# Moving the steps of a software pipeline to other slots, in a fused Mamba, attention and mixture-of-experts kernel

## The chip, the core and the metric

One core of a Trainium2 chip. The engines are TensorE (PE in the profile; its weight loads are PEld), VectorE (DVE), ScalarE (ACT), GpSimd (POOL) and SyncE (SP, which here only starts transfers). Each runs its own queue in order and waits on semaphores. The metric is the device time of one execution in microseconds.

## The reference

The input is 32 sequences of 512 tokens of 256 features in fp32. Cut to what matters:

```python
def block(x):                                   # per sequence
    m = mamba(x)                                # below
    h = layernorm(m + x)
    q = gelu(l2norm(h @ q_w.T + q_b)); k = l2norm(h @ k_w.T + k_b)
    G = (l2norm(q @ w_g, axis=1) * q).sum(1)    # one vector for the sequence
    hs = ((G * k) @ proj_w.T + proj_b) * layernorm(h) @ fl_w.T + fl_b
    h2 = layernorm(hs + h)
    return layernorm(gelu(h2 @ d1_w.T + d1_b) @ d2_w.T + d2_b + h2)

def mamba(x):                                   # 512 channels, 16 states
    u, res = split(x @ in_proj_w.T)
    u = silu(causal_conv4(u))
    dt, B, C = split(u @ x_proj_w.T)
    delta = softplus(dt @ dt_proj_w.T + dt_b)
    h[t] = exp(delta[t] * A) * h[t-1] + delta[t] * B[t] * u[t]    # the recurrence, over t
    y[t] = sum_n h[t, :, n] * C[t, n] + D_skip * u[t]
    return (y * silu(res)) @ out_proj_w.T
```

The block's input is layer-normalised, its output o is layer-normalised again and added to the residual x; the sum is layer-normalised and goes to a top-2 mixture of 8 experts (relu, 512 inner features, capacity 2048 rows each), whose weighted outputs are added, normalised and added to the residual once more.

## The kernel before, in words

Three phases follow one another: the attention phase (Mamba and all of `block`, and the routing of tokens to experts), the expert phase and the combine phase. The change is in the attention phase alone.

A sequence goes through four stages. **pre** normalises x, makes u, g (silu of res), B and C (stored to DRAM and read back as rows spread over all partitions) and delta. **scan** is the recurrence. **post** makes everything from the output projection to the product with d1 and its gelu. **late** is d2, the last norms, the routing and the scatter of the tokens to the experts' rows in DRAM. While sequence b is in scan, b+1 is in pre, b-1 in post and b-2 in late. The loop body holds two sequences, so its back edge comes after every second one.

The scan has NU = 32 steps k: channel group c = k // 8 (128 channels each) and a pair of states. For each k

- ACT makes `dA` (two exponentials, L761; two buffers, so step k+1 waits for scan k-1),
- DVE makes `drive` = du x B row (L1128) and runs SCAN(k) (L1155) into one of four `st` buffers; SCAN(k) waits for PE's add k-4,
- POOL multiplies by the C row, times_c(k) (L543),
- PE adds the result into the bank `y` with two identity products, add(k) (L939). The first add of a channel group stands behind a product with `d_diag` (L936), which waits for the gate of the group before; there is one `y` bank,
- DVE closes a channel group with gate c: u = y x g (L1134). Gate 3 stands at the start of the next sequence's scan, ahead of SCAN(0).
- SP loads the B row and the C row of step k+2 (L375): B rows have two buffers (a load waits for drive k), C rows four (it waits for times_c(k-2)).

Around these the other three stages are laid out by hand. Time is counted in 96 slots, three per k, and every engine has, for every stage, a list `at` with the slot of each of its steps. `run_slots` writes an engine's program slot by slot: first the scan's own part of the slot, then the steps of gates, late, post and pre that are due:

```python
for slot in range(SLOTS * NU):
    if parts is not None:
        parts[slot % SLOTS](slot // SLOTS)
    for stage in stages:
        stage.run_to(slot)
```

So a slot says only where in its own engine's queue a step stands; when it runs depends on the waits. Slot 3k is the load of the rows of k+2 on SP and the first exponential of k+1 on ACT; slot 3k+1 the second exponential, SCAN(k) on DVE and times_c(k-1) on POOL; slot 3k+2 drive(k+1) on DVE and add(k-2) on PE.

The steps that the diff moves, in the order of each list:

- SP: pre: load xin, store xn_rows, zeros to token_rows, store B and C, their first four row loads, load h. post: (nothing but for the last sequence), load x_res, which first waits until the x1 store has landed. late: store x1 (L445), wait until the eight scatters have landed (L448).
- POOL: pre: mean, scale of x; rest0, rest2, log1p0, log1p2 (parts of softplus). post: h scale, h_g, h_b, q scale, hi scale, li_g, li, G, k, h_fl, t_li, s scale. late: s_g, s_b, f scale, o scale, x1, mean and scale of n, and the eight scatters (L633).
- ACT: pre: x sum, x squares, x_normed, xT, four taps, silu u with g0, g1, g2, g3, xd, z0 to z3, abs, exp, exp, the two m, ln, first exponentials of the next scan. post: h_normed, hT, q squares, kT, k squares, li, gelu q, G with proj_g, tT, s_normed, sT, and the gelus of d1_0 to d1_7 in four pairs. late: o_normed, n sum, n squares, n_normed, nT, e2 with den.
- PE: pre: xT, u0 to u3, g0 to g3, xd, dt0 to dt3. post: m0 to m3 (output projection), hT, q (two), k (two), ssk, G, hs (two), tT, fl (two), sT, d1_0 to d1_7. late: d2 (four tiles, each in two halves), nT, dots, cum. dt3 waits for z1, d1_j from j = 4 on for gelu j-4.
- DVE: pre: the convolution (two steps for each of four groups), delta0, delta2, drive(0). gates 0 to 2. post: gate 3, h statistics (L1084) and their aggregation (L1090), q_sum, hi statistics and aggregation, qw, qw2, ssg, t, s statistics and aggregation. late: f statistics (on `stat_late`) and aggregation, f_g, f_normed, o statistics and aggregation, dots to asg (four steps), cum, idx.

The tables of ACT's functions are switched by ACT_TABLE_LOAD when the next function is not in the one at hand.

Of the kernel before, what the change touches and what calls it, by code (L numbers as in the profile page):

```python
# [110 lines left out]
def attention_phase(nc, t, env, sem):  # L111
# [14 lines left out]
    with ExitStack() as ctx:  # L126
# [231 lines left out]
        def _(sp):  # L358
# [19 lines left out]
            def pre(b, par):  # L378
                at = iter((0, 32, 33, 85, 90, 90))
                yield next(at)  # L380
                if not isinstance(b, int) or b > 0:
                    sp.wait_ge(*pre_pe.at("xT", b - 1))
                    sp.sem_inc(carried_sp, 1)
                    sp.wait_ge(xn_stored, 16 * b)
                    sp.sem_inc(carried_sp, 1)
                    sp.wait_ge(*pre_pool.at("log1p2", b - 1))
                    sp.sem_inc(carried_sp, 1)
                    sp.dma_start(xin[:, :, :], x_v[b]).then_inc(x_loaded, 16)
                yield next(at)
                sp.wait_ge(*pre_act.at("x_normed", b))  # L390
                sp.sem_inc(carried_sp, 1)
                sp.wait_ge(*post_dve.at("h_stats", b - 2))
                sp.sem_inc(carried_sp, 1)
                sp.dma_start(xn_v[par], xin[:, :, :]).then_inc(xn_stored, 16)
                yield next(at)
                if isinstance(b, int) and b == 0:
                    sp.dma_start(yr_dram[NTOK:NTOK + P, :], zeros[:, 0:D]).then_inc(token_rows_zeroed, 16)
                zero_row = zeros[:, 0:D].unsqueeze(1).to_broadcast([P, TT, D])
                sp.dma_start(yr_v[b], zero_row).then_inc(token_rows_zeroed, 16)
                yield next(at)  # L400
                sp.wait_ge(*pre_act.at("xd", b))
                sp.dma_start(bc_dram[par], xd[R:NX, :]).then_inc(xd_stored, 16)
                yield next(at)
                sp.wait_ge(xd_stored, 16 * (b + 1))
                sp.sem_inc(carried_sp, 1)
                for k in range(2):
                    for half in range(2):
                        load_rows(b, par, k, half)
                yield next(at)
                if not isinstance(b, int) or b > 0:  # L410
                    load_h(b - 1, 1 - par)
# [16 lines left out]
            def post(b, par, more):  # L428
                at = iter((1, 68))
                yield next(at)  # L430
# [9 lines left out]
            def late(b):  # L440
                at = iter((35, 52))
                yield next(at)
# [12 lines left out]
        def _(pool):  # L455
# [61 lines left out]
            def pre(b, par):  # L517
                at = iter((12, 13, 76, 80, 85, 90))
                yield next(at)
# [44 lines left out]
            def post(b, par, more):  # L564
                at = iter((18, 27, 31, 38, 38, 38, 42, 54, 54, 54, 61, 73))
                yield next(at)
# [35 lines left out]
            def late(b):  # L602
                at = iter((9, 9, 21, 23, 26, 29, 31, 43, 44, 44, 44, 45, 45, 50, 51))
                yield next(at)
# [36 lines left out]
        def _(act):  # L641
# [37 lines left out]
            def pre(b, par):  # L679
                at = iter((6, 17, 17, 21, 21, 27, 39, 41, 44, 44, 46, 49, 50, 57, 61, 62, 69, 69, 70, 73, 73, 80, 82, 95))  # L680
                def junk(tile):
# [96 lines left out]
            def post(b, par, more):  # L778
                at = iter((19, 24, 30, 32, 36, 40, 42, 55, 64, 74, 76, 85, 95, 95, 95))
                yield next(at)  # L780
# [56 lines left out]
            def late(b):  # L837
                at = iter((26, 30, 31, 32, 34, 40))
                yield next(at)
# [25 lines left out]
        def _(pe):  # L865
# [22 lines left out]
            def pre(b, par):  # L888
                at = iter((17, 19, 26, 32, 42, 43, 46, 47, 47, 48, 48, 54, 63, 63))
                yield next(at)  # L890
# [58 lines left out]
            def post(b, par, more):  # L949
                at = iter((2, 3, 9, 10, 24, 26, 26, 29, 31, 43, 48, 55, 57, 64, 65, 67, 79, 80, 84, 84, 89, 89, 92, 92, 92))  # L950
                for tile in range(TT):
# [79 lines left out]
            def late(b):  # L1031
                at = iter((2, 11, 11, 11, 16, 16, 16, 16, 34, 35, 41))
                for tile in range(TT):
# [40 lines left out]
        def _(dve):  # L1074
# [18 lines left out]
            def pre(b, par):  # L1093
                at = iter((27, 31, 34, 35, 39, 40, 40, 42, 95, 95, 95))
                for c in range(KI):
# [41 lines left out]
            def gates(b, par):  # L1137
                at = iter((33, 56, 75))
                for c in range(KI - 1):
                    yield next(at)  # L1140
                    if isinstance(b, int) and b == 0 and c == 0:
                        dve.wait_ge(post_weights_in, 16 * len(POST_IN))
                    gate(b, par, c)
# [23 lines left out]
            def post(b, par, more):  # L1167
                at = iter((0, 11, 14, 30, 36, 37, 44, 46, 54, 61, 71, 72))
                yield next(at)
# [40 lines left out]
            def late(b):  # L1210
                at = iter((21, 21, 22, 23, 23, 23, 38, 38, 38, 38, 43, 43))
                yield next(at)
# [474 lines left out]
```

## Time and profile before

| | |
|---|---|
| time, median of 3 runs | 6070.74 us (6067.43 to 6075.07) |
| the profiled execution's own time | 6070.74 us |
| its span | 6069.0 us |
| busy in the span | PE 88%, DVE 82%, POOL 73%, ACT 63% |
| first SCAN of sequence 14, of 15 | 2322.48 us, 2482.42 us |
| first work of the expert phase on PE, first row of the combine phase on DVE | 5448.8 us, 5953.8 us |

The span runs from the program's first to its last instruction; the rest of the time lies around it. In the rows a line is that of the kernel, a name the tile written and the tiles read; "x8" are eight instructions in one row; what stands in brackets is the time that the engine idled before the row and what ended it. An instruction of PE is issued before the one ahead has ended, so a group of PE is costed by the distance between the starts of two rows, not by its length. The ends of matmuls are modelled.

### The profile page before, as it was taken

To read this page: it belongs to the slowest core of one execution; us is meant where nothing else is said; L and a number is where in the kernel's file an instruction comes from. 1 tells how busy PE (TensorE), PEld (TensorE's weight loads), DVE (VectorE), ACT (ScalarE), POOL (GpSimd) and SP (SyncE) were. 2 spreads that over 40 slices of the span, in tenths; PEclk is the share of its full clock that TensorE was granted. 3 is DMA by queue.
4 is the path that set the end of the run, shared out by engine and by line. 5 is a ranking of instruction groups with operands and counts; after the bars stand their busy time and mean duration, and the time that the engine had idled before them with its cause. 6 is when DMAs were issued, how large, how long until landed. Compare 5 with 4: busy or idle time off the path is not lost. (4 is left out here: it accounts for less than half of the span.)

```text
span 6069.0 us, 72804 instructions
## 1 busy us (share of the span) xinstructions
PE 5334.4 (88%) x17664; PEld 3041.6 (50%) x17664; DVE 4956.8 (82%) x6467; ACT 3842.3 (63%) x6494; POOL 4421.3 (73%) x3005
## 2 busy tenths in 40 slices
PE   5799999999999999999999999999999998749991
PEld 2355555545555555555555545555555555436660
DVE  5899899999989999998998999999999998612226
ACT  5577777777776767776776777777667766411114
POOL 3678777877887777778877887877777777524446
PEclk7899999999999999999999999999999999869995
DMA  7877777776666766766666666666666666305556
GB/s 231 287 259 243 232 235 241 241 232 230 233 233 230 237 227 229 242 233 233 233 224 231 233 226 224 229 225 228 227 221 225 233 231 219 122 28 125 119 119 229
DMA packets 486082, 1316.53 MB, mean 217 GB/s; under 512 B 54687, under 2 KB 194976, under 8 KB 485552
## 3 DMA queue, kind: packets, MB, share of 16 engines
q1 hardware_dynamic: 441424, 1242.65, 61.4%
q0 software_dynamic: 30720, 34.17, 3.1%
q10 hardware_dynamic: 13408, 34.08, 1.5%
q14 instruction: 373, 3.06, 0.2%
q8 instruction: 157, 2.57, 0.2%
HBM read 1189.94 MB, written 138.02 MB: 219 GB/s over the span
## 5 line engine op out<-in xcount | busy, mean ns | idle before, releaser
L543 POOL TENSOR_TENSOR st<-st,C_rows 128x1024 f32<-128x1024 f32 x1024 | 2448.5, 2402 | 423.6 <-DVE st L1155 422.6
L1155 DVE TENSOR_TENSOR_SCAN st<-dA,drive 128x1024 f32<-128x1024 f32 x1024 | 2335.8, 2281 | 182.2 <-PE y L939 114.0
L939 PE MATMUL y<-st,ident 128*128 128x512 f32 x4096 | 1918.4, 603 | 66.4 <-POOL st L543 64.0
L761 ACT ACTIVATE dA<-delta,a_neg 128x511 f32<-128x511 f32 x2048 | 1372.6, 713 | 529.5 <-DVE st L1155 500.3
L1128 DVE TENSOR_TENSOR drive<-du,B_rows 128x1024 f32<-128x1024 f32 x1024 | 1260.2, 1231 | 149.0 <-DMA B_rows<-bc_rows 57.0
L939 PEld LDWEIGHTS y<-st,ident 128*128 128x128 f32 x4096 | 772.6, 194 | 985.8 <-issue 810.2
L908 PE MATMUL pre_bank<-e_abs,in_w 128*128 128x512 f32 x1024 | 507.0, 624 | 86.9 <-ACT e_abs L698 38.3
L1039 PE MATMUL post_bank<-d_w,gT 128*128 128x256 f32 x2048 | 469.3, 380 | 17.7 <-issue 17.0
L1039 PEld LDWEIGHTS post_bank<-d_w,gT 128*128 128x128 f32 x2048 | 388.0, 190 | 114.7 <-issue 65.0
L1456 POOL DMA_INDIRECT token_rows<-O,dest_i x128 | 197.7, 1545 | 306.9 <-DVE O L1503 222.8
L633 POOL DMA_INDIRECT expert_in<-tb,idx x256 | 266.6, 1041 | 156.6 <-issue 78.0
L908 PEld LDWEIGHTS pre_bank<-e_abs,in_w 128*128 128x128 f32 x1024 | 189.1, 195 | 305.2 <-issue 162.0
L761 ACT ACT_TABLE_LOAD x217 | 278.4, 1283 | 82.8 <-DVE delta L1110 79.3
L1105 DVE SCALAR_TENSOR_TENSOR u<-pre_bank,conv_w,u 128x511 f32<-128x511 f32 (+2 forms) x384 | 281.0, 739 | 10.9 <-ACT u L706 6.0
L1027 PE MATMUL pre_bank<-F,d_w 128*128 128x512 f32 x512 | 238.2, 598 | 27.2 <-ACT gT L834 27.2
L723 ACT ACTIVATE delta<-pre_bank,dt_b 128x512 f32<-128x512 f32 x128 | 86.2, 674 | 261.3 <-PE pre_bank L923 261.3
L882 PE MATMUL pre_bank<-out_w,u 128*128 128x256 f32 x1024 | 243.2, 380 | 3.0 <-DVE u L1134 2.7
L1027 PE MATMUL post_bank<-F,d_w 128*128 128x512 f32 x512 | 242.8, 598 | 1.5 <-ACT F L827 1.5
L1439 ACT ACTIVATE I<-bank 128x512 f32<-128x512 f32 x64 | 38.2, 597 | 315.2 <-PE bank L1406 315.2
L882 PE MATMUL post_bank<-F,gT 128*128 128x256 f32 x512 | 154.8, 456 | 87.6 <-ACT F L815 87.6
L1406 PE MATMUL bank<-XT,w 128*128 128x512 f32 x512 | 226.9, 596 | 5.4 <-ACT XT L1431 5.4
L1416 PE MATMUL bank<-w,I 128*128 128x256 f32 x1024 | 228.6, 381 | 3.3 <-issue 3.3
(214 smaller groups left out, 8301.9 us busy)
## 6 DMA issues: line engine op xcount, KB each, us to landing
B_rows<-bc_rows SPq DMA_DIRECT2D x1024, 512.0 KB, 3.9
C_rows<-bc_rows SPq DMA_DIRECT2D x1024, 512.0 KB, 5.0
expert_in<-zeros ACTq DMA_DIRECT2D x22, 768.0 KB, 6.2
X<-expert_in SPq DMA_DIRECT2D x32, 528.0 KB, 4.9
xin<-in_x SPq DMA_DIRECT2D x32, 512.0 KB, 6.4
xn_rows<-xin SPq DMA_DIRECT2D x32, 512.0 KB, 5.0
token_rows<-zeros SPq DMA_DIRECT2D x32, 512.0 KB, 8.0
h<-xn_rows SPq DMA_DIRECT2D x32, 512.0 KB, 6.5
```

The lines of the kernel that those rows point to most:

```text
L543: pool.tensor_tensor(tile[:, :, :], tile[:, :, :], bc[1][k % ROWS[1]][:, :, :], ALU.mult)\
L633: pool.indirect_dma_start(out=xe_dram, out_offset=bass.IndirectOffsetOnAxis(ap=idx[:, tile, choice:choice + 1], axis=0), in_=tb_wide[:, ti ...
L761: return act.activation(dA[k % 2][:, j, 1:L], delta[par][:, c, 1:L], ACT.Exp, scale=a_neg[:, c, n:n + 1])
L882: last = pe.matmul(dst, srcT[:, c, tile * P:(tile + 1) * P], w[:, c, :], start=c == 0, stop=residual is None and c == K - 1)
L908: last = pe.matmul(RB[m % 2][:, :], in_w[:, c, m * P:(m + 1) * P], xT[:, c, :], start=c == 0, stop=c == KD - 1)
L939: last = pe.matmul(Y[:, :], ident[:, :], st[k % RING][:, j, :], start=False, stop=pair == CU - 1 and j == 1)
L1027: last = pe.matmul(FB[j % 4][:, :], d1_w[:, c, j * P:(j + 1) * P], F[:, c, :], start=c == 0, stop=c == KD - 1)
L1039: last = pe.matmul(PB[tile // 2][:, (tile % 2) * D:(tile % 2 + 1) * D], gT[:, c, tile * P:(tile + 1) * P], d2_w[:, c, :], start=c == 0, st ...
L1105: dve.scalar_tensor_tensor(late, RB[c % 2][:, 0:L - 1 - j], conv_w[:, c, 2 - j:3 - j], late, ALU.mult, ALU.add).then_inc(pre_dve.did(f"con ...
L1128: dve.tensor_tensor(DR[:, :, :], DU[:, :].unsqueeze(1).to_broadcast([P, 2, L]), bc[0][k % ROWS[0]][:, :, :], ALU.mult).then_inc(scan_in.di ...
L1155: dve.tensor_tensor_scan(st[k % RING][:, :, :].rearrange("p a l -> p (a l)"), dA[k % 2][:, :, :].rearrange("p a l -> p (a l)"), DR[:, :, : ...
L1416: last = pe.matmul(OB[tile // 2][:, (tile % 2) * D:(tile % 2 + 1) * D], I[n % 2][:, c, tile * P:(tile + 1) * P], w2[e][:, c, :], start=c = ...
```

## The change

Only the lists `at` change. No instruction is added or removed, and no buffer. An entry is a slot, in the order of the steps above.

```diff
--- before.py
+++ after.py
@@ -376,7 +376,7 @@
             def pre(b, par):
-                at = iter((0, 32, 33, 85, 90, 90))
+                at = iter((0, 24, 80, 83, 90, 90))
@@ -426,7 +426,7 @@
             def post(b, par, more):
-                at = iter((1, 68))
+                at = iter((0, 59))
@@ -438,7 +438,7 @@
             def late(b):
-                at = iter((35, 52))
+                at = iter((55, 57))
@@ -515,7 +515,7 @@
             def pre(b, par):
-                at = iter((12, 13, 76, 80, 85, 90))
+                at = iter((6, 18, 77, 85, 94, 95))
@@ -562,7 +562,7 @@
             def post(b, par, more):
-                at = iter((18, 27, 31, 38, 38, 38, 42, 54, 54, 54, 61, 73))
+                at = iter((16, 30, 32, 37, 42, 45, 45, 54, 54, 59, 69, 82))
@@ -600,7 +600,7 @@
             def late(b):
-                at = iter((9, 9, 21, 23, 26, 29, 31, 43, 44, 44, 44, 45, 45, 50, 51))
+                at = iter((4, 6, 24, 26, 30, 32, 34, 46, 47, 47, 47, 50, 50, 50, 50))
@@ -677,7 +677,7 @@
             def pre(b, par):
-                at = iter((6, 17, 17, 21, 21, 27, 39, 41, 44, 44, 46, 49, 50, 57, 61, 62, 69, 69, 70, 73, 73, 80, 82, 95))
+                at = iter((7, 12, 18, 23, 24, 24, 37, 40, 47, 47, 47, 49, 57, 57, 64, 66, 66, 66, 66, 67, 76, 77, 91, 95))
                 def junk(tile):
@@ -776,7 +776,7 @@
             def post(b, par, more):
-                at = iter((19, 24, 30, 32, 36, 40, 42, 55, 64, 74, 76, 85, 95, 95, 95))
+                at = iter((21, 24, 32, 35, 36, 39, 46, 60, 73, 82, 84, 95, 95, 95, 95))
@@ -835,7 +835,7 @@
             def late(b):
-                at = iter((26, 30, 31, 32, 34, 40))
+                at = iter((25, 27, 33, 38, 40, 45))
@@ -886,7 +886,7 @@
             def pre(b, par):
-                at = iter((17, 19, 26, 32, 42, 43, 46, 47, 47, 48, 48, 54, 63, 63))
+                at = iter((17, 21, 23, 33, 42, 43, 44, 49, 49, 52, 53, 60, 61, 61))
@@ -947,7 +947,7 @@
             def post(b, par, more):
-                at = iter((2, 3, 9, 10, 24, 26, 26, 29, 31, 43, 48, 55, 57, 64, 65, 67, 79, 80, 84, 84, 89, 89, 92, 92, 92))
+                at = iter((0, 3, 3, 3, 25, 29, 29, 36, 37, 45, 50, 59, 60, 74, 76, 77, 88, 90, 90, 92, 93, 95, 95, 95, 95))
@@ -1029,7 +1029,7 @@
             def late(b):
-                at = iter((2, 11, 11, 11, 16, 16, 16, 16, 34, 35, 41))
+                at = iter((0, 4, 9, 11, 11, 11, 16, 16, 42, 43, 45))
@@ -1091,7 +1091,7 @@
             def pre(b, par):
-                at = iter((27, 31, 34, 35, 39, 40, 40, 42, 95, 95, 95))
+                at = iter((27, 28, 36, 37, 40, 42, 43, 44, 95, 95, 95))
@@ -1135,7 +1135,7 @@
             def gates(b, par):
-                at = iter((33, 56, 75))
+                at = iter((25, 56, 79))
@@ -1165,7 +1165,7 @@
             def post(b, par, more):
-                at = iter((0, 11, 14, 30, 36, 37, 44, 46, 54, 61, 71, 72))
+                at = iter((0, 15, 15, 29, 34, 38, 46, 46, 52, 64, 79, 79))
@@ -1208,7 +1208,7 @@
             def late(b):
-                at = iter((21, 21, 22, 23, 23, 23, 38, 38, 38, 38, 43, 43))
+                at = iter((20, 21, 22, 22, 23, 24, 44, 45, 45, 45, 46, 46))
```

## Rows read from the trace of the kernel before

**Rows 1.** Timeline of DVE (start us, us, ...): gate 2 (L1134), f statistics (L1084).
```profile
402.20 1.43 DVE L1084 BATCH_NORM_STATS2 stat_late<-post_bank 128x6 f32<-128x256 f32 x4 [2.27 <-PE post_bank L1044]
...
2449.54 0.68 DVE L1134 TENSOR_TENSOR u<-y,g 128x512 f32<-128x512 f32 x1
...
2511.57 1.43 DVE L1084 BATCH_NORM_STATS2 stat_late<-post_bank 128x6 f32<-128x256 f32 x4 [2.05 <-PE post_bank L1044]
...
2609.73 0.68 DVE L1134 TENSOR_TENSOR u<-y,g 128x512 f32<-128x512 f32 x1
...
2673.36 1.42 DVE L1084 BATCH_NORM_STATS2 stat_late<-post_bank 128x6 f32<-128x256 f32 x4 [1.68 <-PE post_bank L1044]
...
4950.48 1.42 DVE L1084 BATCH_NORM_STATS2 stat_late<-post_bank 128x6 f32<-128x256 f32 x4 [2.04 <-PE post_bank L1044]
```

**Rows 2.** Timeline of DVE: two scans with one drive between them.
```profile
2432.52 2.29 DVE L1155 TENSOR_TENSOR_SCAN st<-dA,drive 128x1024 f32<-128x1024 f32 x1
...
2436.23 2.29 DVE L1155 TENSOR_TENSOR_SCAN st<-dA,drive 128x1024 f32<-128x1024 f32 x1
```

**Rows 3.** Windows view, from gate 2's end to the next f statistics.
```profile
core 0: us, PE busy (x) PEld busy (x) DVE busy (x) ACT busy (x) POOL busy (x), PEclk, DMA share, GB/s
2450.22:2511.57 61.35, 60.25 (x201) 37.35 (x202) 56.26 (x41) 42.72 (x71) 48.21 (x28) 1.00 0.79 262
```

**Rows 4.** Waits from 320 to 5210 us (total us, times, longest).
```profile
DVE st L1155 <- PE y L939: 101.2, 56, 6.8
...
DVE drive L1128 <- DMA B_rows<-bc_rows: 53.4, 39, 3.0
```

**Rows 5.** Waits of SP's queue, whole span.
```profile
SPq L448 <- DMA expert_in<-tb,idx: 232.4, 32, 38.4
```

**Rows 6.** Timeline of PE, from sT to the last d2 tile.
```profile
2450.23 1.09 PE L874 MATMUL post_bank<-ident,tb 128*128 128x128 f32 x8 [0.91 <-ACT tb L662]
2451.16 1.02 PE L936 MATMUL y<-u,d_diag 128*128 128x512 f32 x2
2452.02 1.88 PE L939 MATMUL y<-st,ident 128*128 128x512 f32 x4
2453.73 1.88 PE L1027 MATMUL post_bank<-F,d_w 128*128 128x512 f32 x4
...
2482.92 1.89 PE L882 MATMUL pre_bank<-out_w,u 128*128 128x256 f32 x8
...
2485.07 1.89 PE L882 MATMUL pre_bank<-out_w,u 128*128 128x256 f32 x8
...
2503.60 3.62 PE L1039 MATMUL post_bank<-d_w,gT 128*128 128x256 f32 x16
...
2507.49 3.62 PE L1039 MATMUL post_bank<-d_w,gT 128*128 128x256 f32 x16
2510.94 0.59 PE L1044 MATMUL post_bank<-tb,ident 128*128 128x256 f32 x2
```

**Rows 7.** Timeline of ACT: a table load and silu u.
```profile
2400.54 1.28 ACT L710 ACT_TABLE_LOAD   x1
2401.83 1.91 ACT L710 ACTIVATE u<-u 128x2048 f32<-128x2048 f32 x1
```

**Rows 8.** Timeline of POOL: a scatter, times_c(16), times_c(31).
```profile
2404.51 0.97 POOL L633 DMA_INDIRECT expert_in<-tb,idx  x1 [0.30 <-issue]
...
2418.11 2.37 POOL L543 TENSOR_TENSOR st<-st,C_rows 128x1024 f32<-128x1024 f32 x1
...
2475.34 3.25 POOL L543 TENSOR_TENSOR st<-st,C_rows 128x1024 f32<-128x1024 f32 x1 [1.13 <-DVE st L1155]
```

**Rows 9.** DMA issues (KB each, median us to landing).
```profile
B_rows<-bc_rows SPq DMA_DIRECT2D x1024, 512.0 KB, 3.9
...
xn_rows<-xin SPq DMA_DIRECT2D x32, 512.0 KB, 5.0
...
x_res<-in_x SPq DMA_DIRECT2D x32, 512.0 KB, 6.9
x_rows<-x_res SPq DMA_DIRECT2D x32, 512.0 KB, 8.4
```

## The prediction

> **What bounds the kernel now.** Nothing is added to the kernel and nothing taken out: only the slots move at which an engine's queue reaches its steps. So the profile is read for one thing, which waits on the engine that carries the recurrence end last. I took the start of the f statistics (line 1084 on `stat_late`, once in a sequence) as a mark: from the one at 402.20 to the one at 4950.48 us lie 28 sequences, so a sequence takes 162.4 us [rows 1]. VectorE (DVE) runs 32 scans and 32 drives in it; where nothing disturbs them a pair takes 3.71 us (from 2432.52 to 2436.23) [rows 2].
>
> I cut the sequence at gate 2, the third line-1134 product. **Stretch A** goes from the end of gate 2 to the next f statistics: 2450.22 to 2511.57 is 61.4 us, and 2610.41 to 2673.36, over the loop's back edge, 63.0 us; mean 62.2. **Stretch B** is the rest, 162.4 - 62.2 = 100.3 us [rows 1]. In A TensorE (PE) is busy 60.3 of 61.4 us, DVE 56.3 [rows 3]: PE is the bound of A, and the f statistics wait 2.05 us for its last product there [rows 1]. In B DVE is the bound, but for two waits: scans that wait for `y` adds (101.2 us over some 30 sequences; `st` has four buffers, so scan k waits for add k-4) and drives that wait for B rows (53.4 us) [rows 4]. That is 5.15 us a sequence, 4.8 beyond the 0.1 us that each instruction's start costs anyway. They come at k = 18 to 20. GpSimd (POOL) issues eight scatters there, and SP stands behind them: line 448 waits 232.4 us in 32 times [rows 5]. While SP stands, no B row is asked for.
>
> **A after the change.** What opens A for PE is gate 2: it frees the `y` bank, and the third diagonal product and adds 24 to 31 stand behind it. It moves from slot 75 to slot 79, behind SCAN(26). The step groups tT, fl and sT move from PE slots 64-67 and 79 to 74-77 and 88, d1_0 from 80 to 90, and d1_4 to d1_7 from 89-92 to 95. So in B PE idles (adds alone, 1.72 us in every 3.71, at k = 21 to 23), and afterwards it has all eight d1 products with the adds. PE's list from gate 2 to the f statistics, from the distances between row starts [rows 6]: two diagonal products at 0.86 (1.7); eleven adds at 1.72 (18.9); eight d1 at 1.72 (13.8); four m tiles at 2.15 (8.6); four d2 tiles at 3.89 (15.6): 58.6 us. The same list with its waits takes 60.4 us now, 2451.16 to 2511.53, so the method holds. After the change sT is inside the list too (+0.93); the start lags gate 2 by 0.15; add 27 waits some 0.9 us for POOL (DVE reaches SCAN(27) 3.0 us after gate 2, since s statistics and their aggregation, 1.8 us, now follow gate 2; scan 2.3, times_c 2.4, while PE has done add 24 to 26 and sT in 7.1); the last product needs 0.45 to be seen. Sum 61.0 us, and 0.8 for half a back edge (63.0 - 61.4 over 2): 61.8, against 62.2 now. The reordering of d2 and m at slots 0 to 16 changes no sum: add 0 is done 14.2 us after SCAN(0) and SCAN(4) wants it at 14.9; add 2 makes SCAN(6) wait 1.4 us, but the f statistics behind it waited for the last d2 tile anyway.
> DVE's own path in A is 55 us after the change (56.3 now less SCAN(25), SCAN(26) and their drive, plus the s statistics, plus a wait for log1p2, which goes from POOL slot 90 to 95 and makes delta2 some 3 us later). It is shorter than PE's, so these cost nothing; gate 3 waits for add 31, 31 us after gate 2, in place of the 27.9 that DVE would take. ScalarE's gelus, all in slot 95 now, start some 19 us after gate 2 and feed d1_4 at 19.9: hidden by 0.4 us.
>
> **B after the change.** Gate 2 comes later by two scans and one drive: 3.71 + 2.29 = 6.0 us [rows 2]; the s statistics leave B: -1.8. Net +4.2. Up to slot 46 I find the same work with no new wait over 0.2 us: gate 0 at slot 25 asks for add 7, which PE finishes as SCAN(8) ends. Then, from SCAN(16) as zero, if nothing waited: SCAN(17) at 3.7, (18) 7.4, (19) 11.7 with gate 1.
> ScalarE: gelu q moves from slot 42 to 46, silu u with g0 and g1 from 44 to 47, g2 joins them. A switch of tables takes 1.28 us, silu u 1.91 [rows 7]. Starting from e2 (9.4 before SCAN(16)) the queue ends g2 at 1.35 and the exponentials of step 17 at 4.0, of step 18, behind g3 and two more switches, at 8.5. SCAN(17) loses 0.35 us, SCAN(18) 0.75.
> POOL: four scatters (0.97 and a gap of 0.30 each), times_c(15), four more, times_c(16), G and k (2.2 us), times_c(17) [rows 8]. From idx at -3.9 this gives times_c(16) at 12.3, times_c(17) at 17.0. Add 17 ends at 18.9.
> PE: hs01 and hs23 at slots 59 and 60 (3.4 us), dt1, dt2, and then dt3 at slot 61, which waits for z1. z1 is ScalarE's slot 64 and needs dt1: dt1 ends at 23.2, z1 at 24.4, dt3 at 25.4, and only then comes add 18, at 27.1, seen at 27.6. SCAN(22) wants it at 25.3 without waits. That is 2.3 us lost. Today dt3 stands behind add 18.
> SP: the scattered wait at slot 57 finds the scatters landed, so the stop of today is gone. But the x1 store, now slot 55, goes out at 12.9, and slot 59 waits for its landing before x_res is loaded; B row 22 stands behind both. Landings in the trace: x1 store 8.4 us, x_res 6.9, B rows 3.9 [rows 9]; the store's 8.4 is behind another store, and the store of xn_rows takes 5.0. If it takes 5.2, B row 22 lands at 25.5 and adds nothing; if it takes 8.4, at about 28.5 and SCAN(22) starts at 29.7, 2.1 us later still. I take a third of that, 0.7.
> New waits in B: 0.2 + 0.35 + 0.75 + 2.3 + 0.7 = 4.3 us (3.6 to 5.7), in place of 4.8.
> B: 100.3 + 4.2 - 4.8 + 4.3 = 104.0. With A a sequence takes 61.8 + 104.0 = 165.8 us in place of 62.2 + 100.3 = 162.5, +3.3 (2.6 to 4.7).
>
> **The sum.** The tail of gate 2, s, d1 and the adds is in sequences 1 to 30 in full; sequence 0 has no post, 31 no pre, and the drain without scans and the expert and combine phases keep their work. 30 x 3.3 = 98 us. The profiled execution took 6070.74 us (the same as the median), 1.7 of it outside the span: 6169 us, +1.6%.
>
> **A rule on the shared port.** log1p2 (POOL, two SBUF inputs) will run beside delta0 (DVE, two SBUF inputs). The nearest row is times_c(31), which runs beside the two deltas today: it takes 3.25 us instead of 2.37, +0.9 [rows 8]. With +0.9 on log1p2 and times_c(31) each, add 31 still finds its input (27.5 after gate 2, wanted at 28.5): no change. The Trainium skill, "SBUF — State Buffer", section "SBUF: two separate sides", says that the pair is locked for a whole instruction and the loser blocks fully. If it blocked fully, log1p2 would start behind delta0 and times_c(31) behind delta2, add 31 would come 2.1 us later, and each sequence would take 2.1 us more: 6169 + 63 = 6232 us. The row with its 0.9 speaks for less than a full block.
>
> **The rivals.**
> Faster: the stop of SP goes and nothing replaces it (dt3 hidden, exponentials in time). Then B is 100.3 + 4.2 - 4.8 = 99.7, a sequence 161.5, 30 x -0.9: 6044 us. For it speaks that the two waits of [rows 4] are the largest of DVE and that both moved causes were at slots 50 to 52. Against it: it needs new waits under 1.2 us, and dt3 alone has 2.3. Chance 0.10.
> Tie: PE has slack in B that I can't see, so that a part of its list is done ahead, or the new waits are about 1.2 us: 6059 to 6083. Against it: `y` has one bank, so no add passes gate 2. Chance 0.08.
> Forecast, between them and the next: 0.57.
> Dearer: SP's x_res wait holds B row 22 in most sequences (+1.4 to +2 beyond my 0.7), or the port blocks (+2.1): 6211 to 6232, together up to 6290. For it: SP serves one queue in order, and C row 21 behind times_c(17) is also in front of it. Chance 0.25, of which 0.05 is the port's.
>
> **How the numbers follow.** This kernel's runs lie within 0.2%, 12 us, so that is what "same" means. Faster 0.10, same 0.08, slower 0.82. The range leaves out the fastest and the dearest ends: 6085 to 6245.
>
> **What would show it.** Right: gate 2 about 4 us later within B; PE busy without a gap from gate 2 to the f statistics, and DVE waiting for it at gate 3 (line 1134) some 3 us in every other sequence; A near 61.8 and B near 104; line 448 gone from SP's waits; DVE's wait for `y` at k = 22 and ScalarE's exponentials late at k = 17 and 18; drives waiting for B rows less at k = 19, perhaps at k = 22. Wrong: a B under 101 us; DVE idle less at gate 3 than today; a wait at k = 5 to 15 that I walked past, above all n_normed at ScalarE slot 38 and nT at PE slot 42, where PE idles some 6 us by my walk, with DVE's cover of adds up to add 11 done.

## The result, and the profile after

The kernel after takes 6219.19 us (median of 4 runs, 6218.62 to 6222.11), the kernel before 6071.84 us on the same chip (4 runs, 6067.43 to 6075.07): a ratio of 1.0244, 95% interval 1.0226 to 1.0262. That is slower by 147 us where 98 were forecast. The direction and the main mechanism held. Several terms did not, and the size is within the stated range in part because they missed in both directions.

The page of the kernel after, its busy times:

```profile
PE 5404.4 (87%) x17664; PEld 3090.0 (50%) x17664; DVE 5037.9 (81%) x6467; ACT 3627.5 (58%) x6310; POOL 4421.4 (71%) x3005
```

The same marks as in [rows 1], from the timeline of VectorE in the kernel after (start us, us): the f statistics of the first and of the last counted sequence, and gate 2, one scan of the next sequence and the f statistics of one stretch A.

```profile
413.26 1.43 DVE L1084 BATCH_NORM_STATS2 stat_late<-post_bank 128x6 f32<-128x256 f32 x4 [0.16 <-PE post_bank L1044]
...
2528.70 0.67 DVE L1134 TENSOR_TENSOR u<-y,g 128x512 f32<-128x512 f32 x1
...
2586.50 2.29 DVE L1155 TENSOR_TENSOR_SCAN st<-dA,drive 128x1024 f32<-128x1024 f32 x1 [1.93 <-PE y L939]
...
2590.29 1.42 DVE L1084 BATCH_NORM_STATS2 stat_late<-post_bank 128x6 f32<-128x256 f32 x4 [0.16 <-PE post_bank L1044]
...
5103.12 1.43 DVE L1084 BATCH_NORM_STATS2 stat_late<-post_bank 128x6 f32<-128x256 f32 x4 [0.16 <-PE post_bank L1044]
```

Between the first and the last lie 28 sequences: (5103.12 - 413.26) / 28 = 167.5 us a sequence, against 162.4 in [rows 1]: +5.05. This stretch A is 2590.29 - 2529.37 = 60.9 us, against 61.4. Over 24 sequences cut in the same way A means 61.2 us (before 62.1) and B, the rest, 106.3 (before 100.4). So all of the loss is in B. The 1.93 us in front of the scan is SCAN(6) waiting for add 2; over 24 sequences it is 1.48 us, where 1.4 was forecast.

The windows view of that stretch A, to be held against [rows 3]: TensorE is busy 59.99 of 60.92 us, as before.

```profile
core 0: us, PE busy (x) PEld busy (x) DVE busy (x) ACT busy (x) POOL busy (x), PEclk, DMA share, GB/s
2529.37:2590.29 60.92, 59.99 (x201) 37.55 (x202) 54.76 (x45) 36.91 (x66) 46.48 (x30) 1.00 0.73 242
```

VectorE's waits in the kernel after, from 320 to 5350 us (total us, times, longest), for [rows 4]:

```profile
DVE st L1155 <- PE y L939: 99.6, 60, 3.5
DVE drive L1128 <- DMA B_rows<-bc_rows: 88.2, 61, 3.6
DVE delta L1110 <- POOL e_abs L535: 31.1, 29, 1.1
DVE cum L1274 <- PE post_bank L1067: 28.5, 29, 1.8
```

The wait of line 448 [rows 5] is gone from SP's waits, as forecast. But the drives wait more for B rows than before (88.2 us against 53.4), at drives 21 and 22 and no longer at 20 (the one behind SCAN(19)), and two waits are new: the deltas for GpSimd's log1p2 and `cum` for TensorE.

### The profile page after: what moved, and what is told of

It reads as the page before. It is cut to its first block and busy times, and to the rows that moved or that the text cites. A ratio compares the mean times of both kernels' runs of the same rounds, so it can differ in the third digit from the quotient of the medians.

```text
span 6221.4 us, 72620 instructions
## 1 busy us (share of the span) xinstructions
PE 5404.4 (87%) x17664; PEld 3090.0 (50%) x17664; DVE 5037.9 (81%) x6467; ACT 3627.5 (58%) x6310; POOL 4421.4 (71%) x3005
## 5 line engine op out<-in xcount | busy, mean ns | idle before, releaser
L939 PE MATMUL y<-st,ident 128*128 128x512 f32 x4096 | 2001.5, 623 | 223.6 <-POOL st L543 223.6
L761 ACT ACTIVATE dA<-delta,a_neg 128x511 f32<-128x511 f32 x2048 | 1388.9, 713 | 889.1 <-DVE st L1155 855.6
L939 PEld LDWEIGHTS y<-st,ident 128*128 128x128 f32 x4096 | 792.2, 200 | 1233.4 <-issue 846.6
L908 PE MATMUL pre_bank<-e_abs,in_w 128*128 128x512 f32 x1024 | 542.4, 662 | 24.3 <-DVE u L1105 22.7
L908 PEld LDWEIGHTS pre_bank<-e_abs,in_w 128*128 128x128 f32 x1024 | 204.9, 209 | 276.6 <-issue 202.6
L1110 DVE SCALAR_TENSOR_TENSOR delta<-delta,e_abs 128x1024 f32<-128x1024 f32 x64 | 210.4, 3326 | 62.4 <-POOL e_abs L535 62.4
L1055 PE MATMUL post_bank<-emb,F 128*128 128x8 f32 x512 | 111.1, 355 | 137.7 <-ACT F L855 137.7
L1503 DVE TENSOR_SCALAR O<-bank,w_slot 128x256 f32<-128x256 f32 x128 | 53.1, 477 | 213.8 <-PE bank L1416 213.8
```

What stands on the lines that cost most here:

```text
L761: return act.activation(dA[k % 2][:, j, 1:L], delta[par][:, c, 1:L], ACT.Exp, scale=a_neg[:, c, n:n + 1])
L908: last = pe.matmul(RB[m % 2][:, :], in_w[:, c, m * P:(m + 1) * P], xT[:, c, :], start=c == 0, stop=c == KD - 1)
L939: last = pe.matmul(Y[:, :], ident[:, :], st[k % RING][:, j, :], start=False, stop=pair == CU - 1 and j == 1)
```

## The experiments

The ratios are against the kernel before on the same chip, whose median was 6079.99, 6073.41 and 6079.77 us in the three sets. A and B below are means over 24 sequences of the profiled execution. A difference of 30 us is 1 us a sequence.

### The change in two halves

`tail` has the slots around the back edge only; `mid` those from 24 to 63 only. The edits, without the lists that follow the same pattern:

```
# tail                            # mid
gates   (33, 56, 79)              gates   (25, 56, 75)
SP pre  (0, 32, 80, 83, 90, 90)   SP late (55, 57), post (1, 59)
PE post (0, 3, 3, 3, 24, ...,     PE pre  (17, 21, ..., 53, 60, 61, 61)
  57, 74, 76, 77, 88, 90, ...)    POOL late (9, 9, 24, ..., 46, 47, ..., 50)
POOL pre (6, 18, 77, 85, 94, 95)  ACT pre (..., 57, 57, 63, 66, 69, ...)
```

> The kernel before with only the late part of the change, around the back edge: gate 2 at DVE slot 79, t, s statistics, t_li, tT, fl, sT, d1, gelus, exponentials, log1p and the steps up to slot 24, all as in the kernel after; slots 24 to 63 stay. Theory of the forecast (A is TensorE's list from gate 2 on, B is VectorE's path up to gate 2, which grows by two scans and a drive less the s statistics): it alone makes the kernel slower by most of the whole, +3.8 us a sequence as forecast, +3.6 as the trace of the kernel after reads (A -0.8, B's busy part +4.4): 6180 to 6190 us. Rival (the loss comes from the middle, from scatters, C rows, dt3 and the x_res load): this kernel is within 40 us of the one before, 6070 to 6110.

> The kernel before with only slots 24 to 63 of the change (late stages up to the scatters, x1 store and scattered wait at SP slots 55 and 57, x_res at 59, dt3 ahead of add 18, gates 0 and 1); gate 2 stays at slot 75. Forecast: old waits -4.8, new waits +4.3, so -0.5 us a sequence, 6055 us. By the trace of the kernel after (waits of 5.9 instead of 4.3, among them drives 21 and 22 that wait 1.44 and 1.48 for B rows and cum 0.99 for TensorE): +1 to +1.5 us a sequence, 6100 to 6115 us. Rival (the middle makes most of the loss): 6170 to 6220 us.

Measured: `tail` 6220.53 us, ratio 1.0238 [1.0221, 1.0255]; `mid` 6160.10 us, 1.0131 [1.0114, 1.0148]. The late part alone makes nearly the whole loss (+140 us of 147). That is some 30 us above its expected range, and it rules out the rival that blamed the middle. In `tail` A is 61.8 us, the forecast's number, and B 105.5. B without VectorE's idle gaps went from 91.8 to 96.0 us: +4.2, as forecast. What was not forecast is that the waits of B grew by 0.8: SCAN(20)'s wait for add 16 went from 1.90 to 2.53, and 0.48 came for decays at SCAN(23), while the B row wait of drive 20 fell from 1.75 to 1.40.

`mid` (+80 us) met none of its three expectations, because of where I cut: it leaves the vector product t (line 1203) at slot 61 while TensorE makes its input at 59 and 60. The change moves it to 64. VectorE's largest wait in `mid`, from 320 to 5350 us, is the result of that cut:

```profile
DVE tb L1203 <- PE post_bank L882: 131.3, 31, 7.4
```

That is 4.2 us a sequence, more than the 2.7 us by which the kernel is slower. So `mid` doesn't price the middle. The pair `tail` and after does: with the late part in place, the middle adds 0.25 us a sequence by the marks (167.25 to 167.49), and the ratios' intervals lie on each other. Its forecast was -0.5.

### Gate 2 alone

```
-                at = iter((33, 56, 75))
+                at = iter((33, 56, 79))
```

> The kernel before with one number changed: gate 2 at DVE slot 79 instead of 75, behind SCAN(26); the s statistics stay ahead of it. Theory of the forecast: TensorE's list behind gate 2 is the same, so A keeps its 62 us, less some 0.8 for a shorter start lag, and B gets two scans and a drive, +6.0: +5.2 us a sequence, some 6225 us. Rival (TensorE is the bound over the whole sequence, and what it can't do behind a late gate it does ahead of it, or the y bank is not what holds the list): under +1.5 us a sequence, 6070 to 6115 us.

Measured: 6234.76 us, 1.0258 [1.0241, 1.0275], +155 us or 5.2 a sequence, the number expected. That it agrees to the tenth is partly luck: A is 60.7 us, so -1.5 where -0.8 was expected, and B 106.9, so +6.4 where +6.0 was. One number of the change costs as much as all of it. The waits from 320 to 5350 us show who stands on whom (total us, times, longest):

```profile
PE y L936 <- DVE u L1134: 155.9, 36, 5.2
...
DVE u L1134 <- PE y L939: 135.2, 30, 4.7
```

TensorE stands in front of gate 2 for 5.0 us a sequence (mean of 24), and VectorE gets it back at gate 3, where it waits 4.5 us for the last add. Both are idle once, one after the other.

The opposite, gate 2 back at slot 75 in the kernel after with all its new neighbours:

```
-                at = iter((25, 56, 79))
+                at = iter((25, 56, 75))
```

> The kernel after with gate 2 back at DVE slot 75; all else stays, the s statistics at 79 too. In the kernel after TensorE stands 2.08 us in front of gate 2, and add 23 ends only 3.9 us before gate 2, so the gate can't come back by the whole 6 us: TensorE's side wins 2.1 us a sequence, VectorE's side loses 2.5 us waiting for add 23. If TensorE is still the bound of A (forecast): -2.1 us a sequence, 6157 us. If VectorE's path has become as long (its deltas take 6.72 us instead of 4.57 beside log1p2, and gate 3 waits only 0.36 us for TensorE): 0 to +2 us a sequence, 6220 to 6280 us.

Measured: 6329.75 us, 1.0420 [1.0402, 1.0437]: 3.4 us a sequence slower than after. Both theories missed. B is 102.7 us, shorter by 3.6, but A is 68.1, longer by 6.9. The timelines of VectorE and of TensorE behind the gate in one sequence show why:

```profile
2570.11 0.69 DVE L1134 TENSOR_TENSOR u<-y,g 128x512 f32<-128x512 f32 x1 [2.36 <-PE y L939]
```

```profile
2573.35 1.88 PE L939 MATMUL y<-st,ident 128*128 128x512 f32 x4
2575.49 1.98 PE L939 MATMUL y<-st,ident 128*128 128x512 f32 x4 [0.26 <-POOL st L543]
2579.19 1.99 PE L939 MATMUL y<-st,ident 128*128 128x512 f32 x4 [1.72 <-POOL st L543]
2583.08 1.09 PE L874 MATMUL post_bank<-ident,tb 128*128 128x128 f32 x8 [1.91 <-ACT tb L662]
2584.80 1.22 PE L939 MATMUL y<-st,ident 128*128 128x512 f32 x1 [0.63 <-POOL st L543]
```

The windows view of the add that the last line begins (columns as above):

```profile
2584.80:2588.10 3.30, 3.30 (x5) 1.51 (x6) 3.11 (x3) 2.69 (x5) 3.30 (x2) 0.55 0.81 320
```

VectorE waits 2.36 us for add 23, so SCAN(25), SCAN(26) and the s statistics come later; the adds behind it and sT then stand for GpSimd's products and for s_normed. These stops sum to 4.5 us, where the same stretch of after has one of 0.9; the add behind the last of them takes 3.3 us to the next product, in place of 1.72, at a granted clock of 0.55; and the diagonal product starts 1.7 us behind gate 2 and not 0.05, since TensorE is still at fl when the gate opens. Together that is the 6.9. The list from gate 2 on is only 61 us long when its inputs are there. My "TensorE wins 2.1" took its list as fed. The slot of gate 2 and the slots of fl, s and sT belong together:

| a sequence, us | gate 2 at 75 | gate 2 at 79 |
|---|---|---|
| neighbours as before | 162.4 | 167.5 |
| neighbours as after | 170.9 | 167.5 |

### What the old waits were

> The kernel before with one number changed: SP's wait for the scatters at slot 57 instead of 52. If the stop of SP there costs what VectorE's drive 19 waits for its B row (1.75 us a sequence), -0.9 to -1.8 us a sequence: 6018 to 6045 us. Rival: the y adds 14 and 16, held by GpSimd's late products behind the scatters (1.25 and 1.90 us), take the time over, and the B row was hidden beside them: within 12 us of the kernel before.

```
-                at = iter((35, 52))
+                at = iter((35, 57))
```

Measured: 6079.80 us, 1.0002 [0.9992, 1.0012]: no change. The wait of drive 20 for its B row (1.75 us a sequence; the expectation calls it drive 19) is gone, and SCAN(20)'s wait for add 16 has grown from 1.90 to 3.83. TensorE's timeline of that kernel names the cause:

```profile
2417.07 3.78 PE L882 MATMUL post_bank<-F,gT 128*128 128x256 f32 x8 [2.62 <-ACT F L815]
2420.64 1.92 PE L936 MATMUL y<-u,d_diag 128*128 128x512 f32 x2
2422.35 1.96 PE L939 MATMUL y<-st,ident 128*128 128x512 f32 x4
```

The first product that needs the scaled weight F (hs01, slot 55) stands in front of add 16 (slot 56) and waits 2.62 us. In this sequence the clock adds to it: hs01, the diagonal product and the add start 3.57 and 1.71 us apart, where one sequence of the kernel before has 1.83 and 0.86. From the start of hs01 to that of add 16 it is 2.69 to 5.28 us over 24 sequences of either kernel, mean 3.98 before and 4.19 here. SP's stop was real and cost nothing. Moving hs01 behind the add:

```
-  (2, 3, 9, 10, 24, 26, 26, 29, 31, 43, 48, 55, 57, 64, ...)
+  (2, 3, 9, 10, 24, 26, 26, 29, 31, 43, 48, 57, 57, 64, ...)
```

> The kernel before with two numbers changed: the product hs01 (first of two that wait for ScalarE's scaled weight F) at TensorE slot 57 instead of 55, so behind add 16, and SP's wait for the scatters at 57 instead of 52. Reading of the run with SP's wait moved alone: hs01 stands in front of add 16 and waits 2.62 us for F, and SCAN(20) waits 3.83 us for add 16, which without hs01 could be done some 4 us earlier. If so, SCAN(20) no longer waits, t waits 1 us or so for hs23: -2.5 to -3.5 us a sequence, 5975 to 6005 us on the scale of 6080 for the kernel before. Rival (TensorE's list bounds the whole sequence, or the time comes back at the f statistics): within 12 us of the kernel before.

Measured: 6049.33 us, 0.9956 [0.9942, 0.9970]. SCAN(20) starts 2.8 us earlier, but SCAN(21) waits with t for hs23 and gate 2 for add 23, and B is only 0.7 us shorter. So neither theory held: 0.8 us a sequence, a quarter to a third of what was expected. VectorE is not the only bound of B. Two further steps test what the next one is:

```
 # hs_gate1: gates            # hs_gate1_spread: the scatters of POOL late as well
-  (33, 56, 75)              -  43, 44, 44, 44, 45, 45, 50, 51
+  (33, 55, 75)              +  43, 44, 44, 44, 47, 48, 50, 51
```

> The kernel with hs01 behind add 16, and gate 1 at VectorE's slot 55 instead of 56, so ahead of drive 19 and not behind it. Reading of that kernel: TensorE stands 1.64 us in front of gate 1 and then has no gap over 0.7 us up to the f statistics, so from gate 1 on it is the bound, in B too. Then gate 1 earlier by one drive (1.23 us) moves the whole list: -1.0 to -1.25 us a sequence, 6012 to 6020 us. Rival (VectorE is the bound of B, as the forecast had it): no change, 6049 us, since VectorE does the same work in another order.

> The kernel hs_gate1 with the scatters spread (GpSimd slots 43, 44, 44, 44, 47, 48, 50, 51: four, then two, then two before times_c(14), (15), (16)), so that add 14 comes some 2.5 us earlier and SCAN(18), which stands 1.26 us for it ahead of gate 1, doesn't wait. If what starts TensorE's list sets the end: a further -0.8 to -1.26 us a sequence, 5975 to 5995 us. Rival (times_c(15) or xd takes the wait over, or add 15 opens gate 1 no earlier): within 12 us of hs_gate1.

Measured: 6047.36 us, 0.9947 [0.9929, 0.9965], and 6041.72 us, 0.9942 [0.9924, 0.9959]. Both lie within the uncertainty of `hs`, so the numbers are those of both rivals: gate 1 ahead of its drive and the scatters apart change nothing that can be told from zero, and SCAN(18)'s wait for add 14 fell only from 1.23 to 1.05 us. TensorE with hs01 moved, and then with gate 1 earlier:

```profile
2414.44 2.08 PE L936 MATMUL y<-u,d_diag 128*128 128x512 f32 x2 [1.64 <-DVE u L1134]
```

```profile
2406.78 1.13 PE L936 MATMUL y<-u,d_diag 128*128 128x512 f32 x2 [0.29 <-DVE u L1134]
...
2413.84 1.98 PE L939 MATMUL y<-st,ident 128*128 128x512 f32 x4 [0.77 <-POOL st L543]
2416.15 1.98 PE L939 MATMUL y<-st,ident 128*128 128x512 f32 x4 [0.33 <-POOL st L543]
...
2420.77 1.09 PE L874 MATMUL post_bank<-ident,tb 128*128 128x128 f32 x8 [0.72 <-POOL tb L597]
```

TensorE reaches gate 1 nearly without a stop (0.29 us) and then stands for GpSimd, 1.8 us in three places. Between gate 1 and gate 2 of `hs_gate1` (30.4 us, mean of 24 sequences) TensorE is busy for 28.4 us, GpSimd for 28.0 and VectorE for 27.1; in `hs` it is 28.2, 26.3 and 25.6 of 29.1. Three engines within 3 us of each other are the likely reason why single moves of 1 to 4 us bring 0 to 0.8; no run took it apart further. `hs_gate1_spread` beats both kernels of this case, by 0.6% the one before.

### The new waits of the middle

```
 # after_dt3: PE pre             # and in after_dt3_xres: SP post
-  (..., 53, 60, 61, 61)         -  (0, 59)
+  (..., 53, 60, 61, 63)         +  (0, 68)
```

> The kernel after with dt3 at TensorE slot 63 instead of 61, behind add 18 as in the kernel before. The forecast's term: dt3 ahead of add 18 costs SCAN(22) 2.3 us, so -2.3 us a sequence, 6150 us. By the trace of the kernel after dt3 is only one product of 1.0 us ahead of add 18 and B row 22 lands 2.1 us before SCAN(22) starts: -0.8 us a sequence, 6195 us. Rival: B row 22 is all that matters: no change.

> The kernel after with dt3 at TensorE slot 63 and SP's load of x_res at slot 68 instead of 59. x_res waits for the x1 store and goes out 0.6 us ahead of B row 22, which takes 7.8 us to land; C row 21 waits for GpSimd all the same. With both gone SCAN(22) waits only for add 18: -1.0 us a sequence, 6190 us, of which the x_res load makes 0.2. Rival (SP's order is what holds B rows 21 and 22, the dearer case of the forecast): -2 to -2.9 us a sequence, 6130 to 6160 us.

Measured: 6211.58 us, 1.0231 [1.0214, 1.0248], and 6206.84 us, 1.0224 [1.0207, 1.0241]; after itself is 1.0244. The two moves together are worth some 12 us, 0.4 a sequence, and the intervals overlap. Neither run met an expectation that named a gain; dt3 alone is worth some 8 us, not 2.3 us a sequence. B ends 0.9 us earlier in both, A is 0.4 longer. SCAN(22)'s wait for add 18 (1.48 us) goes with dt3 moved, drive 22's for its B row (1.48, then 1.28) with x_res moved, and SCAN(23) then stands 0.72 and 1.69 us for its decays, which are behind z3 and the exponentials on ScalarE. The queue of SP explains where B rows 21 and 22 are; one sequence of the kernel after, SP, GpSimd and VectorE:

```profile
2494.59 0.32 SPq L375 DMA_DIRECT2D C_rows<-bc_rows  x1
2495.29 0.41 SPq L445 DMA_DIRECT2D x_rows<-x_res  x1
2496.25 0.33 SPq L375 DMA_DIRECT2D B_rows<-bc_rows  x1
2499.24 0.32 SPq L375 DMA_DIRECT2D C_rows<-bc_rows  x1
2500.45 0.39 SPq L438 DMA_DIRECT2D x_res<-in_x  x1
2501.05 0.34 SPq L375 DMA_DIRECT2D B_rows<-bc_rows  x1
```

```profile
2491.13 0.98 POOL L633 DMA_INDIRECT expert_in<-tb,idx  x1 [0.30 <-issue]
2492.11 2.39 POOL L543 TENSOR_TENSOR st<-st,C_rows 128x1024 f32<-128x1024 f32 x1
```

```profile
2501.89 1.23 DVE L1128 TENSOR_TENSOR drive<-du,B_rows 128x1024 f32<-128x1024 f32 x1 [1.42 <-DMA B_rows<-bc_rows]
...
2508.88 1.23 DVE L1128 TENSOR_TENSOR drive<-du,B_rows 128x1024 f32<-128x1024 f32 x1 [1.83 <-DMA B_rows<-bc_rows]
2510.97 2.29 DVE L1155 TENSOR_TENSOR_SCAN st<-dA,drive 128x1024 f32<-128x1024 f32 x1 [0.86 <-PE y L939]
```

C row 20 wants the buffer that times_c(16) frees, at 2494.5, because eight scatters lie ahead of it on GpSimd. SP serves in order, so B row 21 leaves at 2496.25 and lands 5.6 us later, 1.42 too late. B row 22 goes out right behind x_res and needs 7.8 us. The last experiment here takes the scatters apart:

```
 # after_spread, on top of after_dt3_xres: POOL late, and SP late (55, 57) -> (55, 62)
-  46, 47, 47, 47, 50, 50, 50, 50
+  46, 47, 49, 50, 52, 53, 55, 56
```

> The kernel after with dt3 at TensorE slot 63, x_res at SP slot 68, and GpSimd's eight scatters spread, two before each of times_c(14) to (17) in place of four and four before times_c(15) and (16) (slots 46, 47, 49, 50, 52, 53, 55, 56; SP's wait for them at 62). If B row 21 is late because SP stands in front of it for C row 20, which waits for times_c(16) behind the scatters, the 1.14 us of drive 21 go, and add 16 comes up to 1.4 us earlier: -1 to -1.5 us a sequence against the kernel with dt3 and x_res moved, 6160 to 6180 us. Rival (the time comes back at the next wait, for decays at SCAN(23) or for times_c(17)): within 12 us of 6207.

Measured: 6216.67 us, 1.0225 [1.0207, 1.0244]: the rival's number, but not by its mechanism. The drives' waits for B rows fall from 1.15 us to 0.1, which shows that SP stood behind GpSimd's scatters. All idle time of VectorE in B falls by 1.9 us a sequence, and SCAN(23)'s wait for decays falls too, from 1.69 to 1.42. What takes the gain back is one small VectorE product, the du ahead of drive 24: it takes 3.07 us in the mean of 24 sequences, and 0.67 in `after_dt3_xres` (a row of it stands in the last section).

### The slow deltas

> The kernel after with ScalarE's ln back at slot 82 and GpSimd's xin factor and log1p0, log1p2 at 80, 85 and 90, as in the kernel before: GpSimd then works only its product times_c(31) beside VectorE's two deltas. The pair of deltas should fall from 6.72 to about 4.57 us. If TensorE bounds stretch A (forecast), the 2.15 us stay hidden behind gate 3's wait for TensorE: within 12 us of the kernel after, 6207 to 6231 us on the scale of 6073 for the kernel before. Rival (VectorE's path is the longer one at the back edge, and the sequence pays for the slow deltas): -1 to -2.1 us a sequence, 6155 to 6190 us.

```
 # POOL pre                      # ACT pre (ln)
-  (6, 18, 77, 85, 94, 95)       -  (..., 76, 77, 91, 95)
+  (6, 18, 77, 80, 85, 90)       +  (..., 76, 77, 82, 95)
```

Measured: 6418.36 us, 1.0553 [1.0534, 1.0572]: some 190 us slower than after, each taken against the kernel before on its own chip, and outside both expectations. The deltas did fall, from 6.72 us a sequence to 4.57. But ln and its two table loads now stand on ScalarE ahead of the copy of sT (line 827), which the kernel after has at slot 84. TensorE waits for it; its timeline and the windows view of the same stretch:

```profile
2625.47 6.36 PE L1027 MATMUL post_bank<-F,d_w 128*128 128x512 f32 x8 [4.06 <-ACT F L827]
```

```profile
2621.40:2625.40 4.00, 0.01 (x1) 0.00 (x0) 0.25 (x1) 3.97 (x6) 4.00 (x2) 0.83 0.86 301
2625.40:2632.00 6.60, 6.53 (x9) 2.82 (x10) 5.75 (x3) 5.28 (x9) 5.07 (x3) 0.59 0.25 71
```

4.06 us of waiting, and then eight products take 6.36 us instead of 3.60 because the granted clock is 0.59: TensorE loses 6.8 us in this stretch A, and over 24 sequences A goes from 61.2 to 67.7. That is nearly all of the +6.6 us by the marks. So this run prices a stop in stretch A, not the deltas; log1p2 without ln moved was not tried.

## Why the prediction was right, and where not

**The bound of A, and what opens it: right.** A was forecast at 61.8 and is 61.8 in `tail`, 61.2 in the kernel after. The single move of gate 2 costs 5.2 us a sequence, as two scans and a drive less TensorE's start lag say. B's busy part grows by 4.2 in `tail`, the forecast's term. One sign missed: gate 3 waits 1.1 us a sequence, as in the kernel before (1.0), where the forecast had some 3 us in every other one.

**"In B VectorE is the bound": only half true.** From gate 1 to gate 2 TensorE and GpSimd are at least as busy. This is the step that failed. It made me credit 4.8 us of old waits as if their removal were a gain. The runs `sent` and `hs` show it: a wait of 1.75 removed brought nothing, one of 3.8 cut to 0.7 brought 0.8. I had also named the wrong cause. The stop of SP was hidden; hs01 in front of add 16 was what SCAN(20) stood for.

**The new waits, 4.3 forecast, sum to some 5.8 in the kernel after, and their parts differ.**
- dt3 ahead of add 18: 2.3 forecast. It waits for nothing there, since dt2 (1.0 us) runs while ScalarE makes z1 (0.7 us); add 18 is late by the one product. SCAN(22) waits 1.5 us for it in the kernel after.
- The x1 store, x_res and B row 22: 0.7 forecast. The store lands in 5.0 us, the value of my own lower case, but behind x_res the B row needs 7.8 us. With B row 21, which I had not counted, the drives wait 2.9.
- ScalarE's exponentials at SCAN(17) and SCAN(18): 1.1 forecast, 0.1 measured. ScalarE loads six tables fewer a sequence after the change (1.28 us each), and its queue has room where I had laid it out full.
- `cum` behind TensorE: 0.2 forecast for all else, 1.2 measured with the small waits at it. I had seen that TensorE would idle some 6 us at nT and had taken it as free, though I named it as the first place to look. The step li stands ahead of the copy of nT on ScalarE and waits 3.10 us for GpSimd. TensorE's timeline and the windows behind that idle time:

```profile
2466.27 2.87 PE L1055 MATMUL post_bank<-emb,F 128*128 128x8 f32 x16 [4.47 <-ACT F L855]
2469.00 3.76 PE L908 MATMUL pre_bank<-e_abs,in_w 128*128 128x512 f32 x4
2472.55 2.56 PE L939 MATMUL y<-st,ident 128*128 128x512 f32 x4
2474.94 1.88 PE L908 MATMUL pre_bank<-e_abs,in_w 128*128 128x512 f32 x4
```

```profile
2466.00:2469.80 3.80, 3.53 (x17) 3.21 (x18) 3.77 (x4) 2.73 (x5) 3.72 (x3) 0.64 0.83 275
2469.80:2474.60 4.80, 4.80 (x8) 1.96 (x7) 3.85 (x26) 2.24 (x4) 2.12 (x1) 0.57 0.62 200
2474.60:2479.00 4.40, 4.40 (x37) 3.11 (x36) 3.54 (x11) 4.36 (x7) 0.00 (x0) 1.00 0.06 23
```

The same four-matmul group takes 3.76 us at a clock of 0.57 and 1.88 at 1.00. The idle time itself was hidden; what it did to the clock, as I read the rows, was not, and `cum` stands 0.99 us a sequence behind it. No run took the two apart.

**The middle as a whole.** Forecast -0.5 us a sequence, measured +0.25 with the late part in place. The four parts above missed by -0.8, +2.2, -1.0 and +1.0, so that their sum is off by only 1.5 is luck. Together with `tail`'s 4.7 instead of 3.8 the middle is the gap between 98 and 147 us. How far the 0.8 us of longer waits in `tail` come from single moves in it (zero rows at SP slot 80, t at 64, the ln at 91) was not separated.

**The shared port: a row misread, at no cost.** I read the 3.25 us of times_c(31) [rows 8] as "less than a full block". The kernel after shows the order of events. VectorE's two deltas (one row) and gate 3:

```profile
2550.94 6.64 DVE L1110 SCALAR_TENSOR_TENSOR delta<-delta,e_abs 128x1024 f32<-128x1024 f32 x2 [1.08 <-POOL e_abs L535]
...
2560.11 0.69 DVE L1134 TENSOR_TENSOR u<-y,g 128x512 f32<-128x512 f32 x1 [0.36 <-PE y L939]
```

GpSimd in the same microseconds, log1p2 and times_c(31):

```profile
2550.84 2.37 POOL L535 TENSOR_TENSOR e_abs<-e_abs,xin 128x1024 f32<-128x1024 f32 x1
2553.15 3.35 POOL L543 TENSOR_TENSOR st<-st,C_rows 128x1024 f32<-128x1024 f32 x1
```

One delta takes 1.20 us where nothing is beside it. Beginning with log1p2's end at 2553.21, a delta (1.1), the product (2.3) and the second delta (1.1) laid end to end give 2557.7; the second delta ends at 2557.58. So they took turns, each standing for what was left of the other's instruction, and the 3.25 of [rows 8] is 0.9 of blocking and a full 2.35 of work. This is what the Trainium skill says in "SBUF — State Buffer", section "SBUF: two separate sides": the loser blocks fully. The trace agrees with it, and my sentence against it was wrong. The +2.1 us that I had priced for that case was wrong too: log1p2 runs ahead of delta0 here, not behind it. VectorE pays (4.57 to 6.72 us a sequence), and since gate 3 waits for TensorE all the same, still 0.36 us in this sequence, A did not grow. The margin is used up, though. And the port did cost time in `after_spread`, where the slow du took 2.4 us a sequence.

## What to carry to other kernels

Find the instruction that opens the list of the engine that bounds the stretch behind it (here one gate that frees a bank), and price its move first: 4 slots of one number made 155 us, and on top of it the rest of the change made about nothing. Price it with its neighbours: at the old slot the new neighbours cost 8.5 us a sequence. A wait in the profile is a gain only if the engines behind it have room; where three engines are within 3 us of each other, try the move before counting it. And an engine's idle time that is hidden can still cost, if its clock falls for it.

## What was not expected of the hardware

- TensorE's granted clock fell behind idle stretches inside a busy list, to a mix of its levels of 1.2 and 2.4 GHz: 0.59 and 0.57 to 0.64 over the next 4 to 7 us behind 4.06 and 4.47 us. The length of the gap alone doesn't tell it: behind 2.08 us in stretch A the clock stayed at 1.00 and the diagonal product took 1.12 us, while behind the 1.64 us of `hs` it took 2.08 and the add 2.59 instead of 1.88. Nor is it the same from one sequence to the next: in 24 sequences of the kernel before, hs01 waits 2.56 to 2.65 us for F, and from its start to that of add 16 the granted clock is anything from 0.50 to 1.00. The windows view of `hs` there:

```profile
2414.40:2418.80 4.40, 4.36 (x7) 1.95 (x8) 3.42 (x2) 4.37 (x9) 4.35 (x3) 0.62 0.76 261
```

- A VectorE operation with two SBUF inputs stood for a whole GpSimd product: 3.36 us for a delta of 1.20. In `after_spread` a du of 0.68 us that began while GpSimd ran two products back to back took longer still, and ended 0.56 us after the second of them:

```profile
2673.68 4.64 POOL L543 TENSOR_TENSOR st<-st,C_rows 128x1024 f32<-128x1024 f32 x2
2674.97 3.91 DVE L1123 TENSOR_TENSOR du<-delta,u 128x512 f32<-128x512 f32 x1
```

- A B row took 5.6 us to land behind one store in the queue and 7.8 us directly behind the load of x_res, against a median of 3.9 in [rows 9].
